# Rotary swap on ScalarE, three projection accumulators, and early row maxima in one bank

**Trace summary.** How to read it: one execution, slowest core, us unless ns; L and a number is a source line. 1 busy time by engine, 2 the same in 40 slices (tenths; PEclk the granted TensorE clock), 3 DMA queues, 4 the chain that set the end, 5 groups by cost and what they waited for, 6 DMA issues and landing times.

```text
span 2228.9 us, 57071 instructions; the slowest of 8 cores (2225.4 to 2228.9 us)
## 1 busy us (share of the span) xinstructions
PE 2099.7 (94%) x19528; PEld 1304.0 (59%) x19528; DVE 1188.9 (53%) x2650; ACT 1073.5 (48%) x2007; POOL 253.8 (11%) x1056
## 2 busy tenths in 40 slices
PE   4499999987999999999999999999999999999995
PEld 2166663433777777777777777777644444444552
DVE  0011115556878878878878878878211111114576
ACT  0112223554887887887888888877400000001453
POOL 1000003452101001001001001001001110000000
PEclk8699999996999999999999999999999999999998
DMA  9997888001000000000000000000277776555134
GB/s 156 169 168 126 132 137 147 10 4 23 9 10 12 10 9 12 10 10 12 10 10 12 10 10 12 10 10 12 46 144 134 133 133 132 116 117 96 39 114 151
DMA packets 66481, 145.73 MB, mean 65 GB/s; under 512 B 38432, under 2 KB 42912, under 8 KB 56224
## 3 DMA queue, kind: packets, MB, share of 16 engines
q0 software_dynamic: 17168, 99.76, 27.1%
q1 hardware_dynamic: 49040, 42.31, 6.9%
HBM read 216.63 MB, written 16.78 MB: 105 GB/s over the span
## 4 chain that ended last, share of the span: by engine, by line
PE 91%; DMA 3%; another core or an unknown queue 2%; issue 1%; DVE 1%; POOL 1%; ACT 1%; POOLq 0%; ACTq 0%; DVEq 0%; SPq 0%
PE psE L761 19%; PE pv L625 12%; PE s L604 12%; PE s L570 11%; PE psK L508 6%; PE psO L522 5%; PE wk L551 5%; PE psC L674 5%; PE s L586 5%; PE psZ L793 3%; PE wk L542 3%; PE psY L830 2%; DMA x<-x_r 2%; PE s L600 1%
## 5 line engine op out<-in xcount | busy, mean ns | idle before, releaser
L1166 DVE TENSOR_REDUCE pm<-s 128x1 f32<-128x512 f32 x896 | 614.8, 689 | 182.6 <-PE s L570 172.2
L963 ACT ACTIVATE P<-s 128x512 bf16<-128x512 f32 x1152 | 595.3, 604 | 68.3 <-PE s L604 65.2
L570 PE MATMUL s<-K,Q 128*128 128x512 bf16 x1152 | 442.0, 385 | 11.1 <-DVE pm L1166 5.8
L761 PE MATMUL psE<-wo,Q 128*128 128x512 bf16 x2048 | 444.5, 380 | 4.2 <-SPq L358 3.6
L625 PE MATMUL pv<-Vx,P 128*128 128x129 bf16 x4608 | 357.4, 219 | 0.7 <-POOL P L460 0.6
L761 PEld LDWEIGHTS psE<-wo,Q 128*128 128x128 bf16 x2048 | 200.6, 98 | 246.5 <-issue 7.1
L625 PEld LDWEIGHTS pv<-Vx,P 128*128 128x128 bf16 x4608 | 302.3, 97 | 70.8 <-issue 3.6
L604 PE MATMUL s<-Q,K 128*128 128x128 bf16 (+3 forms) x4608 | 341.7, 215 | 0.0
L604 PEld LDWEIGHTS s<-Q,K 128*128 128x128 bf16 x4608 | 282.1, 98 | 84.2 <-issue 51.3
L1096 DVE TENSOR_TENSOR x<-psE,xres 128x512 bf16<-128x512 f32 x64 | 44.3, 691 | 357.2 <-PE psE L761 357.1
L953 ACT CAST Vx<-wk 128x512 bf16<-128x512 f32 x256 | 153.3, 599 | 145.0 <-PE wk L551 144.8
(11 more groups left out here) (119 smaller groups left out, 1746.3 us busy)
## 6 DMA issues: line engine op xcount, KB each, us to landing
x<-x_r POOLq DMA_DIRECT2D x32, 1024.0 KB, 24.0
wo<-wo_r POOLq DMA_DIRECT2D x32, 1024.0 KB, 10.2
xres<-x_own SPq DMA_DIRECT2D x16, 1024.0 KB, 10.7
out<-x SPq DMA_DIRECT2D x32, 512.0 KB, 3.8
wqa<-wqa_r POOLq DMA_DIRECT2D x4, 2048.0 KB, 78.3
wqb<-wqb_r POOLq DMA_DIRECT2D x4, 2048.0 KB, 23.9
A<-A_r POOLq DMA_DIRECT2D x32, 128.0 KB, 10.4
B<-B_r POOLq DMA_DIRECT2D x4, 1024.0 KB, 18.1
```

What stands on the lines that cost most here:

```text
L570: pe.matmul(v["p"][f"s1_{n % 2}"][:], v["Q"][:, h * 1024 + t * 128:h * 1024 + t * 128 + 128], v["K"][h % 6][:, g * 512:(g + 1) * 512], sta ...
L761: mm = pe.matmul(v["p"][f"psE{t}"][:], v["Q"][:, h * 1024 + t * 128:h * 1024 + t * 128 + 128], v["wo"][k % 3][:, j * 512:(j + 1) * 512], s ...
L963: act.activation(v["P"][n % RING], v["p"][f"s2_{n % STEP}"][:], AF.Exp, scale=SOFTMAX_SCALE).then_inc(s["ex"], 1)
L1166: dve.reduce_max(top, v["p"][f"s1_{n % 2}"][:], axis=AX).then_inc(s["mx"], 1)
```

**Starting point.**

| | before |
| --- | --- |
| time, median of 3 runs | 2230.77 us (2230.44 to 2257.97) |
| the profiled execution: its time; its span | 2230.53 us; 2228.9 us |
| TensorE busy, of the span | 2099.7 us (94%) |
| VectorE busy | 1188.9 us (53%) |
| ScalarE busy | 1073.5 us (48%) |
| GpSimd busy | 253.8 us (11%) |
| query projection matmuls (L674), first and last start | 348.3 and 486.4 us |
| key and query score matmuls for the maxima (L570), first start | 494.8 us |
| TensorE's wait for GpSimd's row parts (mt), before 510.43 us | 7.98 us |
| key copies by GpSimd (L446) | 4 of 3,594 ns |
| start of the rotary copy (L852) in two turns running | 459.66 and 464.21 us |
| granted clock of TensorE, 485 to 490; 500 to 535; 535 to 540; 540 to 545 us | 1.00; 0.50; 0.92; 1.00 |

**Computes.**

```python
q = _rmsnorm(x @ wq_a.T, q_a_ln_w) @ wq_b.T            # 32 heads of 64 + 64
q_nope, q_pe = (q[..., :NOPE], q[..., NOPE:])
q_pe = _apply_rope(_deinterleave(q_pe), cos, sin)      # x * cos + rotate_half(x) * sin
scores = jnp.einsum('bqhd,bkhd->bhqk', q_full, k_full) * softmax_scale
scores = jnp.where(causal, scores, min)
attn = jax.nn.softmax(scores, axis=-1)                 # needs the maximum of every row
out = jnp.einsum('bhqk,bkhd->bqhd', attn, v) @ wo.T
```

**Change tried.** The rotation matrix and its matmuls are gone. ScalarE copies the rotary half of the accumulator in two pieces of 32 partitions with the halves swapped; the sign now lies in the sine table that the host prepares; VectorE adds the two products from SBUF. There is a third accumulator (psC2). The remaining bank (s1e) takes the scores of 23 of head 0's 36 row maxima, which are found at turns 19 to 31 of the query loop, most turns one before and one after the projection. GpSimd's first row parts and the transpose move into stage 1 too; buffers that they need are moved. The other 13 maxima stay where they were.

```diff
     p.update(psum(nc, [(f"psK{i}", (128, 512), F32) for i in range(4)]
                   + [("psO", (128, 1024), F32), ("psX", (128, 1024), BF16), ("psP", (128, 512), BF16)]))
     p.update(psum(nc, [("psC0", (128, 1024), F32), ("psC1", (128, 1024), F32),
-                       ("psRo", (128, 1024), F32)]))
+                       ("psC2", (128, 1024), F32), ("s1e", (128, 512), F32)]))
     p.update(psum(nc, [("s1_0", (128, 512), F32), ("s1_1", (128, 512), F32),
                        ("s2_0", (128, 512), F32), ("s2_1", (128, 512), F32), ("s2_2", (128, 512), F32),
                        ("s2_3", (128, 512), F32), ("pv", (128, 512), F32), ("wk", (128, 512), F32)]))
...
            25: "k", 29: "v", 31: "v", 33: "k"}
 
 
+EARLY = {19: (0, None), 20: (None, 1), 21: (2, None), 22: (3, 4), 23: (5, 6), 24: (7, 8), 25: (9, 10), 26: (11, 12),
+         27: (13, 14), 28: (15, 16), 29: (17, 18), 30: (19, 20), 31: (21, 22)}
+NE = 23
+
+
+def s1_bank(v, n):
+
+    return v["p"]["s1e"] if n < NE else v["p"][f"s1_{n % 2}"]
+
+
 def work_units():
 
 
...
                                    v["qa"][:, kc * 1024 + hh * 512:kc * 1024 + hh * 512 + 512],
                                    start=(kc == 0), stop=(kc == 7))
             mm.then_inc(s["q_mm"], 1)
-        if n >= 1:
-            o = 64 if (n - 1) % 2 == 0 else 0
-            pe.wait_ge(s["q_rope"], n)
-            if n >= 3:
-                pe.wait_ge(s["q_ready"], n - 2)
-            for hh in range(2):
-                mm = pe.matmul(p["psRo"][o:o + 64, hh * 512:(hh + 1) * 512], v["rot"][o:o + 64, :],
-                               v["b_scr"][o:o + 64, hh * 512:(hh + 1) * 512],
-                               start=True, stop=True, tile_position=(o, o))
-            mm.then_inc(s["q_rot"], 1)
-
+        if second is not None:
+            pe_maxima(pe, v, s, 0, second)
         for unit in WORK.get((-1, n), []):
             if n == 16:
                 pe.wait_ge(s["wkvb"], 32)
...
     order = []
     for b in range(8):
         order += [((-1, 16 + 2 * b), "k", b), ((-1, 17 + 2 * b), "v", b)]
-    order.append(((-1, 35), "m", 0))
+    order.append(((-1, 32), "m", 0))
     order += [((-1, 36 + b), "k", 8 + b) for b in range(4)]
     nk, nv = 12, 8
     for h in range(H + 1):
...
     pool.wait_ge(s["coso"], 32)
     for n in range(H):
         r = slice(64, 128) if n % 2 == 0 else slice(0, 64)
+        if n == 27:
+            pool.wait_ge(s["q_rope"], n)
+            pool.wait_ge(s["kinit_d"], 1)
+            pool_parts(pool, v, s, 0, 0)
+            pool.wait_ge(s["m_lo"], 1)
         pool.wait_ge(s["q_pe"], n + 1)
         if n >= 2:
-            pool.wait_ge(s["q_rot"], n - 1)
+            pool.wait_ge(s["q_ready"], n - 1)
         pool.tensor_tensor(v["b_scr"][r], v["pe_scr"][r], v["sin_o"][r],
                            op=ALU.mult).then_inc(s["q_rope"], 1)
     stage_end(pool, s, 1)
...
         pool.tensor_copy(v["K"][i][r, :], v["kpe"][r, :]).then_inc(s["kinit_p"], 1)
     pool.dma_start(v["wo"][0], d["wo_r"][0]).then_inc(s["wo0"], 16)
     pool.wait_ge(s["kinit_p"], 4)
-    for q in range(2):
-        pool_parts(pool, v, s, 0, q)
+    pool_parts(pool, v, s, 0, 1)
     for h in range(H):
         for t in ORDER:
             if h + 1 < H and t == ORDER[3]:
...
 
     t, g = SLOTS[u]
     n = h * NS + u
-    if n >= 2:
+    if n < NE:
+        pe.wait_ge(s["kinit_k"], 2)
+        pe.wait_ge(s["q_ready"], 17)
+        if n >= 1:
+            pe.wait_ge(s["mx"], n)
+    else:
         pe.wait_ge(s["mx"], n - 1)
     if FRESH[u]:
         pe.wait_ge(s["k_ev"], 2 * (8 * (h // 2) + g + 1))
-    pe.matmul(v["p"][f"s1_{n % 2}"][:], v["Q"][:, h * 1024 + t * 128:h * 1024 + t * 128 + 128],
+    pe.matmul(s1_bank(v, n)[:], v["Q"][:, h * 1024 + t * 128:h * 1024 + t * 128 + 128],
               v["K"][h % 6][:, g * 512:(g + 1) * 512], start=True, stop=True).then_inc(s["s1"], 1)
 
 
...
 
     pe.wait_ge(s["x_ev"], 16)
     for n in range(H + 1):
+        first, second = EARLY.get(n, (None, None))
+        if first is not None:
+            pe_maxima(pe, v, s, 0, first)
         if n < H:
-            acc = p[f"psC{n % 2}"]
+            acc = p[f"psC{n % 3}"]
             pe.wait_ge(s[f"wqb{n // 8}"], 16)
-            if n >= 2:
-                pe.wait_ge(s["q_cp"], n - 1)
-                pe.wait_ge(s["q_a"], n - 1)
+            if n >= 3:
+                pe.wait_ge(s["q_cp"], n - 2)
+                pe.wait_ge(s["q_a"], n - 2)
             for kc in range(8):
                 o = kc * 1024 + n % 8 * 128
                 for hh in range(2):
...
 
     pe.wait_ge(s["kinit_k"], 2)
     for t in ORDER:
-        for g in range(t + 1):
-            pe_maxima(pe, v, s, 0, LAST[t] - t + g)
+        for u in range(max(NE, LAST[t] - t), LAST[t] + 1):
+            pe_maxima(pe, v, s, 0, u)
         for unit in WORK.get((-1, 32 + POS[t]), []):
-            pe_work(pe, v, s, unit)
+            if unit[0] == "k":
+                pe_work(pe, v, s, unit)
     pe.wait_ge(s["kinit_p"], 4)
     pe.wait_ge(s["nm"], 32)
     for h in range(H + 1):
...
             act_own(act, v, s, g)
 
     for n, h in enumerate(QHEADS):
-        acc = p[f"psC{n % 2}"]
+        acc = p[f"psC{n % 3}"]
         nope, pe_ = (slice(0, 64), slice(64, 128)) if n % 2 == 0 else (slice(64, 128), slice(0, 64))
         act.wait_ge(s["q_mm"], n + 1)
         if n >= 2:
             act.wait_ge(s["q_rope"], n - 1)
-        act.copy(v["pe_scr"][pe_], acc[pe_, :]).then_inc(s["q_pe"], 1)
+        lo, hi = slice(pe_.start, pe_.start + 32), slice(pe_.start + 32, pe_.stop)
+        act.copy(v["pe_scr"][lo], acc[hi, :])
+        act.copy(v["pe_scr"][hi], acc[lo, :]).then_inc(s["q_pe"], 1)
         act.copy(v["Q"][nope, h * 1024:(h + 1) * 1024], acc[nope, :]).then_inc(s["q_cp"], 1)
         for unit in WORK.get((-1, n), []):
             act_work(act, v, s, unit)
...
         r = slice(64, 128) if i == 0 else slice(0, 64)
         dve.tensor_copy(v["K"][i][r, :], v["kpe"][r, :]).then_inc(s["kinit_k"], 1)
     dve.wait_ge(s["coso"], 32)
+    for i in range(2):
+        dve.memset(v["pm"][i], -3.0e38)
+    dve.memset(v["mt"][0], 0.0)
+    dve.memset(v["mt"][1], 0.0).then_inc(s["kinit_d"], 1)
+    dve.wait_ge(s["kinit_d"], 1)
     for n in range(H + 1):
+        first, second = EARLY.get(n, (None, None))
         if n < H:
             r = slice(64, 128) if n % 2 == 0 else slice(0, 64)
             dve.wait_ge(s["q_pe"], n + 1)
             if n >= 2:
                 dve.wait_ge(s["q_ready"], n - 1)
-            dve.tensor_tensor(v["a_scr"][r], p[f"psC{n % 2}"][r, :], v["cos_o"][r],
+            dve.tensor_tensor(v["a_scr"][r], p[f"psC{n % 3}"][r, :], v["cos_o"][r],
                               op=ALU.mult).then_inc(s["q_a"], 1)
+        if first is not None:
+            dve_maxima(dve, v, s, 0, first)
         if n >= 1:
             h = QHEADS[n - 1]
             r = slice(64, 128) if h % 2 == 0 else slice(0, 64)
-            dve.wait_ge(s["q_rot"], n)
+            dve.wait_ge(s["q_rope"], n)
             dve.wait_ge(s["q_a"], n)
             dve.tensor_tensor(v["Q"][r, h * 1024:(h + 1) * 1024], v["a_scr"][r],
-                              p["psRo"][r, :], op=ALU.add).then_inc(s["q_ready"], 1)
+                              v["b_scr"][r], op=ALU.add).then_inc(s["q_ready"], 1)
+        if second is not None:
+            dve_maxima(dve, v, s, 0, second)
+            if second == LAST[ORDER[3]] + 1:
+                dve_rows(dve, v, s, 0, 0)
+    dve_turned(dve, v, s, ("m", 0, None))
     stage_end(dve, s, 1)
 
-    for i in range(2):
-        dve.memset(v["pm"][i], -3.0e38)
     for i in range(2):
         ms = dve.memset(v["Vx"][i].rearrange("p (k w) -> p k w", w=VSTRIDE)[:, :, 128:129], 1.0)
     ms.then_inc(s["kinit_d"], 1)
-    dve.memset(v["mt"][0], 0.0)
-    dve.memset(v["mt"][1], 0.0).then_inc(s["kinit_d"], 1)
-    dve.wait_ge(s["kinit_d"], 2)
-    for u in range(NS):
+    for u in range(NE, NS):
         dve_maxima(dve, v, s, 0, u)
-        if u == LAST[ORDER[3]]:
-            dve_rows(dve, v, s, 0, 0)
-        if u == LAST[ORDER[3]] + 1:
-            dve_turned(dve, v, s, ("m", 0, None))
     for h in range(H + 1):
         for i in range(NS if h < H else STEP):
             if h + 1 < H:
...
         dve.wait_ge(s["m_red"], 2 * h - 2)
     top = pm[:, t * 8 + g:t * 8 + g + 1]
     if g == t:
-        dve.tensor_tensor_reduce(v["masked"][POS[t] % 2], v["p"][f"s1_{n % 2}"][:], v["amask"], 1.0, -3.0e38,
+        dve.tensor_tensor_reduce(v["masked"][POS[t] % 2], s1_bank(v, n)[:], v["amask"], 1.0, -3.0e38,
                                  op0=ALU.add, op1=ALU.max, accum_out=top).then_inc(s["mx"], 1)
     else:
-        dve.reduce_max(top, v["p"][f"s1_{n % 2}"][:], axis=AX).then_inc(s["mx"], 1)
+        dve.reduce_max(top, s1_bank(v, n)[:], axis=AX).then_inc(s["mx"], 1)
 
 
 def dve_rows(dve, v, s, h, q):
```

More of the change, by code:

```diff
@@ L72, in _deint_perm @@
     return p
[L75 to L80, removed]
 def prepare_inputs(inp):
```

(23 more changed lines are left out.)

**Predicted.** TensorE was taken to set the pace, with a loop through the early scores' one bank from head 21. At full clock -10 + 60 + 2 - 24 = +28 us, plus 18 for a slower clock: 2277 us, range 2255 to 2298.

**Outcome.** The edit cost 2.3% of the run time.

The changed kernel takes 2281.8 us, median of 4 runs (2280.89 to 2282.14), for 2230.77 us before. The ratio is 1.0231, with a 95% interval of 1.0215 to 1.0247: 2.3% slower, some 51 us. In many runs some cores were granted a lower clock and took longer than the rest, among them seven of the nine runs of the kernel before (2255 to 2260 us, beside 2230.67 and 2232.2) on which the experiments' ratios rest, a second run of the filled kernel (2309.27 us) and the profiled run of the swap alone (cores 4 and 5 at 2242 us, the others at 2210 to 2219), so that fastest runs are set beside those ratios, which look too good, and the swap alone is read on core 0.

What follows compares the result with a forecast made beforehand.

Steps and rivals of the forecast that it cites:

- The chain at full clock: Query loop from head 21: copies, product, maxima and addition in series make heads 10.2 us for 4.55; 60 us lost.
- The turn that is less caught: Query loop from head 21: one head is held up less by the waits and takes 8.2 us.
- The one bank: Query loop from head 21: the single bank for the early scores closes a loop between TensorE and VectorE.
- The clock: Projections in the loop: TensorE idles over half of each head, matmuls at 0.5 to 0.7 add 16 to 36, taken 18.
- a clock that holds: Strongest way to the other side: clock holds through the loop, about 2258 us, no change by the 2% bound (same 0.44).
- The rotation removed: First 21 heads of the query loop: about 0.5 us saved in each, some 10 us.
- The third copy: Query loop: a third ScalarE copy of about 1.01 us still fits beside the projection, with three accumulators.
- The stretch behind the barrier: After the loop: thirteen maxima and GpSimd's four key copies (14.4 us) need about 15 us, saving 24.
- the tail: End of the query loop, before the stretch behind the barrier: adds 2 or 3 us.

Runs made afterwards that it cites:

- the filled kernel: The changed kernel plus 200 TensorE matmuls whose results are not used, in turns of the query loop; 2263.37 us in the profiled run.
- the swap alone: The changed kernel without early maxima, GpSimd's first parts and the transpose back behind the barrier; fastest run 2220.44 us, ratio 0.9924 to the kernel before.

**Why the prediction was right, and what it named too narrowly.**

**The main cause.** The kernel got 51 us slower because VectorE reads the early scores too late in each turn of the query loop: the eleven turns from 20 to 31 lost 81.0 us, and the savings elsewhere (10.3 us in the turns before them, 23.4 behind the barrier) don't make up for it. With both readings moved ahead of the turn's cosine product, and nothing else changed, these turns took 67.0 us for 131.0, and the fastest run took 2216.78 us, where the kernel before took 2230.67 and the change as made 2280.89.

**The chain at full clock, forecast 60 us.** The step said that TensorE's second score waits in the one bank for a reading that stands behind two swap copies and the product, that the next turn's score waits for the second reading, and that 6.5 us pass from a projection's end to the next one. In the trace of the changed kernel the two waits are 4.44 and 1.06 us and the gap is 6.7 (449.22 to 455.92). With TensorE kept busy by extra matmuls, so that projections again took 3.61 us, such a turn took 10.26 to 10.65 us, 10.4 in the mean; 10.2 was forecast. The turn that is less caught took 9.6 us for the 8.2 of the forecast. Over eleven turns that leaves 64 us of loss. The Trainium skill says in its page "PSUM — Partial Sum Buffer" (Engine vs sequencer instructions) that VectorE's queue is strictly first in, first out. The trace agrees: in one turn the first score was computed at 443.58, and its reading, with nothing else to wait for, started at 452.82, right behind a product that waited for the copies.

**"The one bank" is only half of the step.** The prediction named the bank as what closes the loop, though its chain held VectorE's order as well. With two banks, two accumulators and the order kept the eleven turns still took 99.1 us; with one bank and another order 67.0. The order is the larger part. The size of the forecast didn't depend on the difference, the remedy does.

**The clock, forecast 18 us.** The step said that TensorE idles over half of each turn, that the granted clock falls for it, and that projections at 0.5 to 0.7 of the speed add 16 to 36 us; 18 was taken from that span, near its low end, and not worked out. The granted clock was 0.75 over the eleven turns, for 1.00 before. TensorE idled 56.2 of their 131.0 us, 43% of the time, in most turns 4.3 to 4.4 us before the second score and 0.4 to 1.1 before the next turn's first. Projections took 4.2 to 6.3 us for 3.62, in the mean 5.3, which is 0.68 of the speed. Extra matmuls in the idle places brought 1.00 back from 460 us on and took 17.1 us off the eleven turns and 18 off the kernel, to 2263.4 us, where the forecast had 2258 for a clock that holds. The step was right in kind; that its size was so near is in part luck.

**The rotation removed, forecast -10 us.** The first twenty turns took 73.1 us for 83.4, which is -10.3. The forecast had 0.5 us in each of 21 turns. In the trace the first sixteen save 9.9 us, most of them 0.65 each, and the next four only 0.35 together, since the first early scores already hold TensorE there (one turn takes 5.45 us for 4.54). That the sum agrees is in part luck. With the early maxima left out altogether, the new rotary path and the third accumulator made the whole loop 14.5 us shorter (118.9 for 133.4). The third copy fits beside the projection: at turns of 3.45 us TensorE was busy 40.00 of 40 us with the projections.

**The stretch behind the barrier, forecast -24 us, and the tail, +2 or 3.** The tail is the time from the loop's last turn to GpSimd's key copies. The stretch went from 38.3 to 14.9 us, -23.4, and GpSimd's four key copies (14.55 us) fill it. The tail grew by 1.0. From the forecast 2277 to 2281.8 us the larger part is the chain, 64 us for 60; the stages that do the same work before and after differ by 2.8.

**The expectation that missed** was that of the kernel whose VectorE reads the early scores first: 55 us for the eleven turns at a clock of 1.00, where 67.0 were measured. It left out that the addition is longer beside GpSimd (last section), that the scores still pass one bank by hand-over, which took mostly 0.5 to 1.2 us of TensorE's time where it waited, and that the granted clock was 0.83 from 440 to 450 us.

**What to carry to other kernels.**

When work is slipped into an idle bank of a running loop, look not at whether the engines have room for it but at what stands ahead of it in the queue of the engine that empties the bank. Here VectorE was busy 43 of 131 us and TensorE still waited for it in every turn, since a reading that was ready stood behind one that was not. Price the idle time of TensorE twice: once as itself, once as the slower clock of the matmuls after it (here 64 us were lost at full clock, and 17 more hung on the clock). And price what the slipped-in work can gain at best: with the readings moved ahead, the early maxima cost the loop 21.3 us and saved 23.0 behind the barrier, so that nearly all of that kernel's gain over the kernel before comes from the new rotary path.

**What the runs showed of the hardware that was not expected.**

VectorE's addition now reads both operands from SBUF, and it took 1.97 to 2.00 us in nearly all of the first twenty turns, for 1.21 to 1.23 before, when one operand came from PSUM. From the timeline of the kernel after, three additions with GpSimd's product ahead of each, and the last of the loop with none beside it:

```profile
415.56 2.12 POOL L444 TENSOR_TENSOR b_scr<-pe_scr,sin_o_sb 64x1024 bf16<-64x1024 bf16 x1 [2.03 <-ACT pe_scr L857]
...
417.12 1.64 DVE L1068 TENSOR_TENSOR Q<-a_scr,b_scr 64x1024 bf16<-64x1024 f32 x1
...
429.23 2.12 POOL L444 TENSOR_TENSOR b_scr<-pe_scr,sin_o_sb 64x1024 bf16<-64x1024 bf16 x1 [1.79 <-ACT pe_scr L857]
...
430.46 1.97 DVE L1068 TENSOR_TENSOR Q<-a_scr,b_scr 64x1024 bf16<-64x1024 f32 x1
...
441.55 2.11 POOL L444 TENSOR_TENSOR b_scr<-pe_scr,sin_o_sb 64x1024 bf16<-64x1024 bf16 x1 [10.20 <-ACT pe_scr L857]
...
443.36 1.39 DVE L1068 TENSOR_TENSOR Q<-a_scr,b_scr 64x1024 bf16<-64x1024 f32 x1
...
564.13 1.22 DVE L1068 TENSOR_TENSOR Q<-a_scr,b_scr 64x1024 bf16<-64x1024 f32 x1
```

GpSimd's products end at 417.68, 431.35 and 443.66, the additions at 418.76, 432.43 and 444.75: each 1.08 or 1.09 us later, however early it had started. So the addition did its work only once GpSimd had finished, and the product from PSUM and SBUF that runs beside the same GpSimd instruction kept its 1.22 or 1.23 us. The Trainium skill says in "SBUF — State Buffer" (SBUF: two separate sides) that VectorE and GpSimd share a port pair which an instruction of VectorE with two SBUF inputs and one of GpSimd that reads SBUF take in turn, each for its whole length. These rows agree with it. Within the projection's 3.45 us the longer addition was hidden; where VectorE reads the early scores first, it delayed the readings, as one stood right behind an addition of 1.91 us. It goes the other way too: GpSimd's small cast of the row parts took 0.88 us beside an addition (at 501.85, ended with it at 502.7) and 0.20 elsewhere.
